# A graph layer's query steps: the product with the states moved behind the second half of the queries

## The diff under test

On TensorE the second half of the queries moves ahead of the product with the states. On VectorE the evacuation of that half moves ahead of the norm of the product and of the split of the transposed tile before it. The instructions, their waits, buffers and counts stay the same.

```diff
                     transposes(6, lnx).then_inc(S["lnT_ready"], 1)
+                if at(0, T):
+                    if at(1, T):
+                        pe.wait_ge(S["q_biased1"], c)
+                    nodes_unit([1], hi, lo, [1], DIAG[1]).then_inc(S["q_ready1"], 1)
                 if at(2, T + 2):
...
                     m.then_inc(S["o_ready"], 1)
-                if at(0, T):
-                    if at(1, T):
-                        pe.wait_ge(S["q_biased1"], c)
-                    nodes_unit([1], hi, lo, [1], DIAG[1]).then_inc(S["q_ready1"], 1)
                 if at(0, 1):
...
                                              ALU.add, ALU.mult).then_inc(S["q_normed"], 1)
+                if at(0, T):
+                    evac(1)
                 if at(2, T + 2):
                     dve.wait_ge(S["o_ready"], c - 1)
...
                                       ln_hi[:, :, ds(c * P - 3 * P, P)], ALU.subtract).then_inc(S["lnT_lo"], 1)
-                if at(0, T):
-                    evac(1)
                 if at(0, 1):
                     take_state(3)
```

## The computation

```python
q = x + x @ Wq.T + bq                       # 1250 x 1024, 16 heads of 64
q = silu(q) + 0.5
q = q / (norm(q, axis=-1) + 1e-06)          # per head
out = einsum('bhnd,bhde->bhne', q, state)   # state: 64 x 64 per head
mu, var = out.mean(-1), out.var(-1)         # over all 1024
out = (out - mu) * rsqrt(var + 1e-05) * ln_g + ln_b
out = out @ Wo.T + bo
```

## Baseline

| | |
|---|---|
| time, median of three runs | 1770.26 us |
| the profiled execution's own time | 1771.84 us |
| its span | 1770.3 us |
| PE busy | 1681.1 us (95%) |
| DVE busy | 968.5 us (55%) |
| ACT busy | 537.9 us (30%) |
| POOL busy | 463.3 us (26%) |
| chain that ended last, by engine | PE 78%, DVE 7%, POOL 6%, issue 3%, DMA 3%, ACT 2% |
| queries' loop in the trace | about 474 to 637 us |

### One profiled run, no edit

One profiled execution on the slowest core, in us unless ns is written; L12 is line 12 of the kernel. 1 busy time (PEld: TensorE's weight loads), 2 busy tenths in 40 slices (PEclk: granted clock), 3 DMA queues, 4 the chain that ended last, 5 costly groups with the idle time before them and its releaser, 6 DMA issues.

```text
span 1770.3 us, 26581 instructions
## 1 busy us (share of the span) xinstructions
PE 1681.1 (95%) x9268; PEld 868.9 (49%) x9268; DVE 968.5 (55%) x1910; ACT 537.9 (30%) x721; POOL 463.3 (26%) x424
## 2 busy tenths in 40 slices
PE   8999999999999999999999999999999899999970
PEld 4454444444455544455555554444445555545530
DVE  6656877866567743468784664434434433333325
ACT  4442332334345530033331224311111122222215
POOL 2211111148854447600000000012332122212213
PEclk9999999999999999999999999999999999999995
DMA  6210110144301024301123577655566587589336
GB/s 245 76 48 25 48 48 25 48 151 145 98 25 48 24 84 155 119 31 48 54 92 120 194 254 268 240 188 190 205 215 262 199 291 218 159 275 300 81 55 237
DMA packets 72352, 247.34 MB, mean 140 GB/s; under 512 B 11968, under 2 KB 12224, under 8 KB 72256
## 3 DMA queue, kind: packets, MB, share of 16 engines
q1 hardware_dynamic: 47920, 173.77, 27.3%
q0 software_dynamic: 24336, 72.29, 14.2%
HBM read 166.03 MB, written 79.99 MB: 139 GB/s over the span
## 4 chain that ended last, share of the span: by engine, by line
PE 78%; DVE 7%; POOL 6%; issue 3%; DMA 3%; ACT 2%; DVEq 0%; SPq 0%; ACTq 0%; POOLq 0%
PE ps L828 14%; PE ps L830 14%; PE ps L829 14%; PE ps L1085 5%; POOL bucket_rows L631 4%; PE ps L1237 3%; PE ps L1239 2%; PE ps L1238 2%; PE ps L838 2%; PE ps L1174 2%; PE ps L1173 2%; PE ps L1064 2%; PE ps L1069 2%; PE ps L1251 2%; PE ps L1252 2%
## 5 line engine op out<-in xcount | busy, mean ns | idle before, releaser
L828 PE MATMUL ps<-wslot,act_hi 128*128 128x512 f16 x1280 | 485.8, 380 | 2.5 <-DVE wslot L1578 1.5
L829 PE MATMUL ps<-wslot,act_hi 128*128 128x512 f16 x1280 | 485.7, 379 | 0.0
L830 PE MATMUL ps<-wslot,act_lo 128*128 128x512 f16 x1280 | 485.6, 379 | 0.0
L830 PEld LDWEIGHTS ps<-wslot,act_lo 128*128 128x128 f16 (+1 forms) x1280 | 125.3, 98 | 151.4 <-issue 0.6
L828 PEld LDWEIGHTS ps<-wslot,act_hi 128*128 128x128 f16 (+1 forms) x1280 | 125.3, 98 | 141.9 <-issue 1.8
L829 PEld LDWEIGHTS ps<-wslot,act_hi 128*128 128x128 f16 (+1 forms) x1280 | 125.3, 98 | 139.1 <-issue 0.5
L631 POOL DMA_INDIRECT bucket_rows<-pay,idx x157 | 173.7, 1106 | 46.3 <-issue 46.3
L624 POOL TENSOR_TENSOR nrm<-ssq,half_pow 128x8 f32<-128x8 f32 x40 | 77.1, 1928 | 236.8 <-DVE ssq L1826 236.5
L795 POOL DMA_INDIRECT sums<-yo,sum_i x27 | 42.9, 1589 | 257.6 <-DVE yo L2204 248.3
L1578 DVE SCALAR_TENSOR_TENSOR wslot<-stage,wslot 128x1024 f16<-128x1024 f32 (+1 forms) x72 | 84.8, 1219 | 11.8 <-ACT wslot L1299 11.7
L1299 ACT ACTIVATE wslot<-stage 128x1024 f32 (+1 forms) x72 | 71.9, 1045 | 52.2 <-PE ps L830 32.9
(11 more groups left out here) (331 smaller groups left out, 2765.4 us busy)
## 6 DMA issues: line engine op xcount, KB each, us to landing
stage<-in_weights SPq DMA_DIRECT2D x72, 512.0 KB, 4.2
expert_slots<-expert_w SPq DMA_DIRECT2D x8, 4096.0 KB, 18.6
z_prep_in<-in_weights SPq DMA_DIRECT2D x20, 512.0 KB, 4.9
expert_w<-z_prep_out SPq DMA_DIRECT2D x20, 512.0 KB, 3.0
f_prep_in<-in_weights SPq DMA_DIRECT2D x18, 512.0 KB, 9.3
expert_w<-f_prep_out SPq DMA_DIRECT2D x18, 512.0 KB, 5.4
agg_prep_in<-in_weights SPq DMA_DIRECT2D x16, 512.0 KB, 6.4
expert_w<-agg_prep_out SPq DMA_DIRECT2D x16, 512.0 KB, 5.8
```

What stands on the lines that cost most here:

```text
L828: pe.matmul(ps[:, b, :], lh, w_at(s, pos, 0, 0, 512), start=(pos == 0), stop=False)
L829: pe.matmul(ps[:, b, :], lh, w_at(s, pos, 1, 0, 512), start=False, stop=False)
L830: m = pe.matmul(ps[:, b, :], ll, w_at(s, pos, 0, 0, 512), start=False, stop=(pos == KC - 1))
```

## Forecast, written ahead of the run

The prediction took TensorE to bound the queries' steps. 3.6 us from the middle steps and 1.6 us before the output product sum to 5.2 us, less a few tenths for drain steps: 1765.2 us, range 1761.5 to 1769.5.

## Timing with the edit

Run time stayed within half a per cent, down by 0.31%.

With the change the kernel takes 1766.47 us (median of eight runs, 1763.28 to 1768.32) against 1771.88 us before (eight runs, 1768.1 to 1773.74). The ratio is 0.9969, 95% interval 0.9957 to 0.998. That is 5.4 us less by the medians and about 5.5 us by the ratio (0.31%, interval 0.2 to 0.43%).

What follows compares the result with a forecast made beforehand.

Steps and rivals of the forecast that it cites:

- The middle steps: Queries' middle steps: the product's waits for the low part vanish, 1.03 + 0.17 us in each of three pairs, 3.6 us.
- Both remove the wait: Queries' middle steps: the bias 2.5 us earlier and the second unit, about 5.2 us, before the product each remove its wait.
- The wait in front of the output product: After the last step: 1.6 us read as waiting for bank 1, which the earlier bias removes.
- A few tenths for tighter drain steps: Drain, where no unit stands ahead of the product: a few tenths of a us taken off the 5.2 us gain.
- The danger that was named: Conversion steps: VectorE's chain from the norm to scaling overruns, query transposes wait some 2 us per step, 1774 us; slower: 0.07.

## Review

### Why the prediction was right

**The forecast and its sum.** 1765.2 us was forecast and 1766.47 us measured. The forecast gain was 5.1 us (1770.26 less 1765.2); the loop's own gain in the trace is 5.20 us, and the measured one about 5.5 us (ratio 0.9969, 0.9957 to 0.998). The forecast time lies 1.3 us low because the kernel before, too, took 1.6 us more in eight runs (1771.88 us) than in the three that the forecast started from. That the gain fits within a few tenths is partly luck: two terms of the sum were too small, by 0.6 and 0.2 us, a third was 0.6 us off the other way, and they cancelled. The forecast gave nearly the same chances to a gain above and below 0.3%; the measured 0.31% (0.2 to 0.43%) does not tell these two apart.

**The main cause of the outcome.** TensorE bounds this stage and lost time in it only by waiting for VectorE's results. In the kernel before, the product with the states started about 1.2 and 0.35 us late in turn in five of the middle steps, and the output product 1.8 us late behind the last one; with both halves of the change both are gone and every middle step takes the 13.45 us of TensorE's own work. Neither half alone gave a gain: with the second unit alone moved on TensorE the kernel took 1778.6 us (ratio 1.0035), with the bias alone moved on VectorE 1773.53 us (1.0005), against 1772.85 us of the kernel before in the same comparison. Together the unit of 5.2 us in front of the product covers the low part, and the bias right behind its unit keeps the scaled queries in time and frees bank 1 for the output product.

**The middle steps: right that the wait goes, sized too small.** The prediction took 3.6 us from the profile's idle times, 1.03 and 0.17 us in each of three pairs. There were in fact three waits near 1 us and two of 0.17, 3.35 us; the six waits of 4.8 us in total had the drain's 1.5 us among them. But by the starts of the product the five steps took 14.57, 13.79, 14.64, 13.80 and 14.64 us, where 13.45 is the work: 4.2 us. Every wait cost some 0.17 us more than its row shows. The row counts from the modelled end of the last matmul, and the next unit could have begun before that end: the eight transposes that start at 570.56 are shown for 1.04 us, but the eight at 564.51, shown for the same 1.04 us, take 0.87 us to the next start at 565.38, where nothing waits. The Trainium skill says so of the records (Perfetto Trace Analysis, Tensor Engine Instruction): the end of a matmul is estimated from its size and an SBUF delay, and not observed. The trace agrees, by these 0.17 us.

**"Both remove the wait": this step failed.** The prediction counted the second half's bias, 2.5 us earlier, towards the low part that the product waits for. The bias did start 2.5 us earlier behind its unit, but the low part came 0.4 us later in the steps with a conversion of weights and 0.4 us earlier in the others, because norm and split had changed sides and stood behind the bias in the same queue. With the bias alone moved the product waited 1.01 us in six middle steps instead of 1.0 and 0.17 in turn. What removes the wait in the changed kernel is the unit in front of the product: with that alone moved, the product waited in no middle step. The bias's part is another one: without it the scaled queries came late for their transposes by up to 1.4 us.

**The wait in front of the output product: right.** One idle time of 1.6 us was named only "issue" in the profile and was read as a wait for bank 1, freed by the last bias. It vanished whenever the bias stood right behind its unit (full change, and the bias alone moved) and grew to 4.6 us when the bias came later (unit alone moved). By starts it was worth 1.8 us.

**"A few tenths for tighter drain steps": right in kind, too small.** In the first drain step no second unit stands in front of the product any more, while the late norm still keeps the low part back: a new wait of 0.55 us by its row, and 0.74 us over the drain. The drain's old wait of 1.5 us stayed (1.45 us). So the 5.94 us gained ahead of the drain (about 4.2 and 1.8 us), less 0.74, make 5.20.

**The danger that was named did not come.** Norm, split, sum of squares, power and scaling had to fit into a step of 13.4 us even with 2.35 us of conversion on VectorE; about 11 us were forecast for them from the product's end. In a step with a conversion they took 12.1 us (576.21 to 588.28), as the conversion and the first half's bias stood ahead of the scaling, and 11.3 us in the next one. In the longer of the two the scaled queries were ready at 588.28 and their transposes started at 589.66, so 1.4 us were left. The later stages gave nothing back: TensorE's waits behind the loop add up to 17.4 us before and 17.2 us after.

**Only one place had to move.** With TensorE's order as before, and the bias put between norm and split, the kernel took 1766.69 us (ratio 0.9969), the same as the full change. The norm is then done about when the second unit ends, the bias starts 0.2 to 0.3 us after the unit, and the split falls into the time in which ScalarE works, so that the low part ends at 582.16, 1.4 us before the product starts at 583.54. This is why the bias first of all was no gain and the bias second was: in front of the norm it makes VectorE idle for 3.15 us, and norm and split then stand ahead of the low part; behind the norm the idle time is 0.63 us.

### What to carry to other kernels

Where an engine in the shadow feeds the bounding one, count from its queue what stands between the input and the result that is waited for: an early start of the first link is worth nothing if the work it passed lands in front of the last link. Put work whose input is ready into the time in which the queue would wait anyway, and the urgent operation right behind the event that releases it. Two moves that only pay together are best judged by the start of the operation that waits, since each alone may only move the wait; and a row's idle time is a lower bound there, the distance between starts is what the step costs.

### What the runs showed of the hardware

With the second unit alone moved, TensorE stood idle for 4.63 us in front of the output product, and the matmuls behind it ran at half the clock. The busy time and the granted clock of that kernel's TensorE in short stretches (us, PE busy, the granted clock PEclk as a share of full speed, then DMA):

```profile
600.00:608.50 8.50, 8.37 (x62) 1.00 0.00 0
608.50:614.00 5.50, 1.02 (x8) 0.94 0.00 0
614.00:616.00 2.00, 1.84 (x5) 0.50 0.04 9
616.00:618.00 2.00, 2.00 (x9) 0.80 0.01 4
618.00:622.00 4.00, 4.00 (x30) 1.00 0.00 0
```

and its timeline:

```profile
614.16 0.58 PE L828 MATMUL ps<-wslot,ln_hi 128*128 128x512 f16 x1 [4.63 <-issue]
614.54 0.63 PE L829 MATMUL ps<-wslot,ln_hi 128*128 128x512 f16 x1
...
616.25 0.63 PE L830 MATMUL ps<-wslot,ln_lo 128*128 128x512 f16 x1
616.67 0.44 PE L828 MATMUL ps<-wslot,ln_hi 128*128 128x512 f16 x1
```

A granted clock of 0.50 is the lower level, 1.2 GHz. The six matmuls from 614.16 started about 0.42 us apart instead of 0.215, and the first 24 took 6.46 us (614.16 to 620.62) instead of 5.18 us, 1.3 us on top of the wait. This is part of why that kernel took 1778.6 us. Behind waits of 1.0 to 1.6 us in the queries' loop, in all the kernels here, the granted clock stayed at 1.00.
